# Row sums of a softmax written by ScalarE's exponentials instead of a VectorE reduction

**Profiler page.** The page is one execution under the profiler, slowest core; times in us unless marked ns, Lnnn a source line. Parts: engine busy times, 40 slices in busy tenths (PEclk is TensorE's granted clock), DMA queues, the critical chain, the costliest instruction groups (busy, mean ns, idle before and its releaser), DMA issues. The chain is left out here.

```text
span 2507.3 us, 52491 instructions
## 1 busy us (share of the span) xinstructions
PE 2192.4 (87%) x17232; PEld 1134.3 (45%) x17232; DVE 1786.3 (71%) x2855; ACT 1494.4 (60%) x3102; POOL 982.4 (39%) x844
## 2 busy tenths in 40 slices
PE   4799999999998767999999999866999999999986
PEld 2455555555554233444444444323555555555553
DVE  3677777777776367777777777536777777787772
ACT  4567767767767323555555555525667667677663
POOL 0666657666665020000000000005766666666660
PEclk9899999999999877999999999969999999999997
DMA  3011011110101021111111111000111011110011
GB/s 93 20 25 22 21 25 37 30 31 21 25 21 22 29 81 54 34 34 34 34 35 34 34 35 35 18 28 18 24 22 24 21 41 27 31 25 21 21 24 38
DMA packets 58213, 78.17 MB, mean 31 GB/s; under 512 B 9684, under 2 KB 28968, under 8 KB 58120
## 3 DMA queue, kind: packets, MB, share of 16 engines
q1 hardware_dynamic: 58120, 76.95, 11.8%
HBM read 34.06 MB, written 8.39 MB: 17 GB/s over the span
## 5 line engine op out<-in xcount | busy, mean ns | idle before, releaser
L1145 DVE TENSOR_REDUCE nm<-psr 128x1 f32<-128x512 f32 (+3 forms) x768 | 415.6, 555 | 156.4 <-PE psr L772 127.7
L1461 POOL TENSOR_TENSOR pr<-pr,psum_e 128x512 f32<-128x512 f32 x256 | 261.5, 1043 | 434.9 <-DVE psum_e L932 434.9
L1474 POOL TENSOR_TENSOR t<-qkn,rope_n 128x512 f32<-128x512 f32 x256 | 395.4, 1567 | 83.6 <-DVE qkn L954 83.6
L1443 POOL TENSOR_TENSOR rope_n<-ropec,scl 128x128 f32<-128x128 f32 x32 | 16.2, 507 | 758.5 <-DMA scl<-qkscale 758.5
L1309 ACT ACTIVATE prT<-psr 128x512 f32<-128x512 f32 x256 | 142.8, 595 | 262.4 <-PE psr L631 261.4
L769 PE MATMUL psr<-pr,prT 96*128 96x512 bf16 (+3 forms) x768 | 256.8, 336 | 44.2 <-DVE nm L1145 32.1
L1321 ACT ACTIVATE pr<-ps,nmax 128x128 f32<-128x128 f32 x1024 | 278.6, 390 | 5.3 <-DVE nmax L982 4.8
L586 PE MATMUL ps<-wqkv_s,hs 128*128 128x512 f32 x512 | 248.2, 608 | 25.8 <-DVE hs L919 9.1
L1393 ACT ACTIVATE t<-ps 128x1024 f32<-128x1024 f32 (+3 forms) x256 | 207.2, 863 | 103.5 <-PE ps L783 103.4
L1480 POOL TENSOR_TENSOR t<-t 128x512 f32<-128x512 f32 x128 | 221.0, 1726 | 88.8 <-DVE t L964 80.6
L1393 ACT ACTIVATE qkn<-ps 128x512 f32<-128x512 f32 (+3 forms) x256 | 105.8, 437 | 209.4 <-PE ps L786 203.6
(11 more groups left out here) (145 smaller groups left out, 4360.8 us busy)
## 6 DMA issues: line engine op xcount, KB each, us to landing
vprev<-vown SPq DMA_DIRECT2D x260, 128.0 KB, 2.3
prT<-scratch SPq DMA_DIRECT2D x64, 144.0 KB
pr<-scratch SPq DMA_DIRECT2D x192, 48.0 KB
wqkv_s<-wqkv SPq DMA_DIRECT2D x4, 768.0 KB, 4.4
scratch<-qT SPq DMA_DIRECT2D x24, 128.0 KB, 2.3
scratch<-oT SPq DMA_DIRECT2D x24, 128.0 KB, 2.3
prT<-stack_tail SPq DMA_DIRECT2D x64, 48.0 KB
prT<-x SPq DMA_DIRECT2D x8, 256.0 KB, 3.2
```

The source lines that it names most:

```text
L1145: dve.tensor_reduce(nm[:, u % 2, half, t:t + 1], psr[:, bank, 0:cols_n], axis=AX, op=ALU.max, negate=True).then_inc(p1_max.sem, 1)
L1461: pool.tensor_tensor(half, half, psum_e[:, b % 2, 1, 4 * h:4 * h + 4].unsqueeze(2).broadcast_to([P, 4, P]), ALU.mult).then_inc(p_norm.sem, 1)
L1474: pool.tensor_tensor(dst, src, tab, ALU.mult).then_inc(t2_done.sem, 1)
```

**Old kernel.**

| what | before |
|---|---|
| median of the timed runs | 2497.23 us |
| the profiled execution, its own time / its span | 2509.04 / 2507.3 us |
| granted TensorE clock, mean share of full speed | 0.957 |
| TensorE busy | 2192.4 us (87%) |
| VectorE busy | 1786.3 us (71%) |
| ScalarE busy | 1494.4 us (60%) |
| GpSimd busy | 982.4 us (39%) |

**Task.**

```python
# one local layer; 8 heads of 64, windows of 64 tokens
h = shift_token(x)
q, k, v = split(h @ wqkv, 3)                 # to heads
q, k = l2norm(q) * qs, l2norm(k) * ksc
q, k = rotary_xpos(q, k)
sim = einsum('bhwid,bhwjd->bhwij', 8 * bq, look_around(bk))   # 64 x 128 per window
attn = softmax(where(mask, -max, sim), axis=-1)
o = einsum('bhwij,bhwjd->bhwid', attn, look_around(bv))
x = x + o @ wo
# then layer norm, w1, a * gelu(g), w2, residual
```

**Patch.** Each of the eight exponentials of a row is given an accumulator output, one column of the tile in which the row sums stand. VectorE's reduction of the exponentials is taken out, with the semaphore that it signalled; its reciprocal then waits for the exponentials' semaphore, as the reduction did.

```diff
-        esum_done = one("esum_done", 4)
...
                     need(dve, exp_done, *tile, b + 1)
-                    dve.tensor_reduce(psum_e[:, b % 2, 0, :], pr[:, b % 2, :, :], axis=AX, op=ALU.add).then_inc(esum_done.sem, 1)
-                    need(dve, esum_done, *tile, b + 1)
                     need(dve, p_norm, *tile, 2 * (b - 1))
                     dve.reciprocal(psum_e[:, b % 2, 1, :], psum_e[:, b % 2, 0, :]).then_inc(rsum_done.sem, 1)
...
                     for j in range(UNITS):
                         last = act.activation(pr[:, u, j, :], ps_s[:, j // 4, (j % 4) * P:(j % 4 + 1) * P], ACT.Exp,
-                                              bias=nmax[:, u, j:j + 1])
+                                              bias=nmax[:, u, j:j + 1], accum_out=psum_e[:, u, 0, j:j + 1])
                     last.then_inc(exp_done.sem, 1)
```

More of the change, by code:

```diff
@@ L257, in program @@
             "vector": [v_sb[1], hs_ready, ss_red, qkn_done, t1_done, rot_done, max_done,
-                       esum_done, rsum_done, y1_done, hc_done, hn_done, glu_done, yo_done, p1_max, nm_done, n1_done,
+                       rsum_done, y1_done, hc_done, hn_done, glu_done, yo_done, p1_max, nm_done, n1_done,
                        r1_done, n2_done, n3_done, nT_sb, vh_done, osum_done, orec_done, o_done],
```

**After the run.** Slower: a run takes 1.4% more time than it did.

The changed kernel takes 2536.92 us (median of 4 runs, 2530.57 to 2539.45) against 2498.04 us before (median of 4); the ratio, estimated from all of these runs, is 1.0144 with a 95% interval of 1.0112 to 1.0175 (the two medians alone give 1.0156). By the medians it is slower by 39 us.

What follows compares the result with a forecast made beforehand. TensorE was taken to set the pace in the local layers, held up most by ScalarE's copy to kT. A tile loses 2 x 0.9 - 0.4 = 1.4 us, 32 tiles 45 us: 2543 us, range 2488 to 2600 us.

Steps and rivals of the forecast that it cites:

- TensorE sets the pace, and what holds it up most is the copy to kT on ScalarE: Local layers: TensorE waits 98 times for kT before the second half of the scores, 148.5 us in all.
- The accumulator output is one more short instruction, 0.11 us net, 0.9 us for eight: ScalarE's exponentials: each gets an extra instruction, estimated from the shortest activation of 0.22 us less an overlap.
- The rival that the accumulator output costs almost nothing: ScalarE: output nearly free, VectorE gains 0.6 us a tile at s = 3, kernel near 2478 us; chance of faster 0.20.
- Two steps of four pass this on, 2 x 0.9 = 1.8 us a tile: Exponentials of s = 3 delay the layer norm's rstd, those of s = 0 the kT copies; elsewhere ScalarE has slack.
- VectorE's reduction is worth 0.4 us a tile: At s = 3, without the reduction, VectorE's centring and ScalarE's square and exponentials come earlier, gaining 0.4 us a tile.
- A loss of 1.4 us a tile: Net per tile of the local layers: 2 x 0.9 us of ScalarE delay less VectorE's 0.4 us; 45 us over 32 tiles.

**Why the prediction was right in its number and wrong in its sum.**

The change made the kernel slower, 2536.92 us against 2498.04, where 2543 us had been forecast. The main cause of the loss is TensorE's clock. The local layers run in 32 tiles, repetitions of some 47 us with four steps each; 26 of them, all but the first two and the last of each of the two stages of 16, are called steady here. After the change TensorE waits 1.86 us, and not 1.14, for ScalarE's copy of the transposed keys in the second step of a tile; in 18 of 26 steady tiles the granted clock then falls to half for about 3.5 us (a mean of 0.57 over 4 us), and such a throttled tile takes 48.2 us in place of 46.5. That is 1.66 us in each such tile, about 30 us in the profiled execution, while tiles at full clock are 0.34 us shorter than before; together the 26 steady tiles are 21.6 us longer. The first two tiles of the two stages, where the pipeline fills, add 7 us (162.1 against 155.0). With four idle-filling matmuls put into that wait, and ScalarE, VectorE and GpSimd left as changed, the clock stayed full in all 26 and the kernel took 2500.74 us, level with the 2502.80 us of before in the same rounds (ratio 0.9998, 0.9981 to 1.0015).

- "TensorE sets the pace, and what holds it up most is the copy to kT on ScalarE." Right, and it is the place where the loss begins: the wait grew from 148.5 to 166.9 us over the span on the weight loads, and from 81.1 to 109.2 us on the matmuls.
- "The accumulator output is one more short instruction, 0.11 us net, 0.9 us for eight." Right in kind, a little large: a read of 226 ns appears behind each exponential, the distance of two exponentials grows from 0.26 to 0.34 us, and eight take 2.91 us in place of 2.18, so 0.73 us more. The rival that the accumulator output costs almost nothing falls with it.
- "Two steps of four pass this on, 2 x 0.9 = 1.8 us a tile." Too large. With the accumulator outputs alone, and VectorE's sums kept, a tile took 1.09 us more. At the second step the 0.7 us went through in full; at the first only 0.40 us was left, since TensorE there already waited for the layer norm.
- "VectorE's reduction is worth 0.4 us a tile, won in the last step through ScalarE; its sums precede GpSimd's scaling, which TensorE hardly waits for." This is the step that failed. With the reduction gone and no accumulator outputs, the probabilities left unnormalised, a tile took 1.59 us less, 45.28 against 46.87, and the kernel 2448.96 us. In the last step nothing was won: ScalarE's square started 0.59 us earlier, its exponentials only 0.02 us. The gain comes in three other places: 0.52 us at the layer norm, where VectorE's last two instructions of the norm start no earlier but take 0.50 us less; 0.66 us at the transposition of the probabilities that GpSimd has scaled, since the reciprocal is ready earlier; and 0.41 us at the transposition of the rotated q and k, where GpSimd's sum waits for a product of VectorE that starts 1.12 us earlier and takes 1.32 in place of 2.07 us. The waits for GpSimd were small in the list (12.7 and 9.1 us over the span on the matmuls, 30.0 and 18.1 on the weight loads) and still ended last on TensorE's path in two of a tile's four steps.
- What the sum left out was the clock; it has no term for it and gives no reason. By the order of work the change is a gain: the halves give 1.09 - 1.59 = -0.50 us a tile, and together they measured -0.34. A loss of 1.4 us a tile had been forecast from a delay that is more than won back; about 1.3 us was measured in a throttled tile, for another reason (48.2 against 46.87). That the two numbers agree is chance. (Added up, the forecast's own terms give 2542 us, not 2543.)

Where the clock's fall comes from was narrowed to one row: with the sums written by ScalarE for that row of four alone whose exponentials precede the wait, 19 of 26 tiles were throttled; with that row alone undone, none. The Trainium skill, page "TensorE: Matmul & The Clock Gate", section "Part 1: The HAM clock gate", says that the array's clock is throttled by default and that activity releases it, with 1.2 and 2.4 GHz as the two levels; the traces agree as far as they go, since the same wait with more work in it keeps 1.00.

The long wait does not suffice for a fall. With the accumulator outputs alone it lasted 1.85 us in tiles of 47.96 us, and only one of 26 was throttled; throttled and unthrottled tiles of the changed kernel have the same waits too. In the traces the clock changes only at times of a regular grid, and the place of the wait on it parts the tiles. Where the wait of 1.85 us or more began between 0.1 us before and 1.19 us after such a time, all 38 tiles fell; where it began later, none of 40. With a wait of 1.12 to 1.20 us none of 29 fell at the same places. This was read from the traces afterwards. No run moved the wait on purpose, so a test of the place by itself stays open.

**What to carry to other kernels.**

Price work moved between engines on both sides by the waits that end last in each step, small totals included: here 1.6 us a tile hung on three waits of TensorE's matmuls that sum to about 31 us in the profile. When a change lengthens a wait of TensorE, compare the granted clock of equal pieces of work before and after, tile by tile; a mean of 0.949 against 0.957 looked harmless and was the whole loss. If the clock is the cause, a few repeated matmuls in the wait show it, and here they were all that was needed to be level with before, though not to gain.

**What the runs showed of the hardware that was not expected.**

- A wait of 1.85 us can be followed by about 3.5 us at half clock in most repetitions of a tile (18 or 19 of 26) in one program and in one of 26 in another that waits just as long. The place where the wait begins, against the times at which the clock changes, parts the 38 tiles with a fall from the 40 without.
- The clock's fall shows as longer matmuls, not as waits: in the throttled tile TensorE's busy time is 43.98 us and in the other 42.30, for the same 394 matmul records.
- Taking work from VectorE changed the speed of instructions elsewhere: GpSimd's multiplications for the rotation fell from 1567 to 1315 ns on average, while VectorE's own copy to hs, which now falls in another place, took 1.21 us in place of 0.63. With the reduction gone and no accumulator outputs, VectorE's product with rstd took 0.88 us in place of 1.19, from the same starting time. Which pairs of instructions hinder each other was not tested.
